# Cross attention: the third pair's k and q copied one head later

### Which function is being tuned?

```python
def cross(q, k, v, attn_mask, Wq, Wk, Wv, Wo, num_heads=16):
    qh, kh, vh = proj_heads(q, Wq), proj_heads(k, Wk), proj_heads(v, Wv)   # 64 features a head
    scores = jnp.einsum('bhqd,bhkd->bhqk', qh, kh) + attn_mask
    probs = jax.nn.softmax(scores, axis=-1)
    ctx = jnp.einsum('bhqk,bhkd->bhqd', probs, vh)
    return jnp.einsum('bse,de->bsd', ctx.transpose(0, 2, 1, 3).reshape(b, s, -1), Wo)
x = x + cross(layernorm(x), ctx_1024, ctx_1024, mask, Wq, Wk, Wv, Wo)
```

### Which lines change?

The third pair's k is copied by ScalarE in step 1, behind the exponentials of the second head, where it was copied in step 0. VectorE takes its low part in step 2, behind the masks of the third head, where it did so in step 1. The third pair's q is projected by TensorE in step 2 instead of 1, copied by ScalarE in step 3 instead of 2, and its low part is taken in step 4 instead of 3. The other pairs stay where they were.

```diff
--- before.py
+++ after.py
@@ -821,6 +821,8 @@
 
         def next_projection(n):
 
+            if n == 1 or n == 2:
+                return (2, 0) if n == 2 else None
             if n % 4 == 1 and n // 4 + 2 < ET:
                 return n // 4 + 2, 0
             if n % 4 == 3 and n // 4 + 3 < ET:
@@ -1057,7 +1059,9 @@
                         act.wait_ge(s["values_ready"], n - 2)
                     act.activation(pt[:, 0, :], T2[0][:], ACT.Copy).then_inc(s["probs_placed_by_scalar"], 1)
 
-                if next_projection(n - 1):
+                if n == 1:
+                    place(2, 1)
+                elif n and next_projection(n - 1):
                     place(*next_projection(n - 1))
                 if n % 4 == 3 and n // 4 < len(SPLIT):
                     i = n // 4
@@ -1141,7 +1145,9 @@
             for n in range(NHD + 3):
                 if n < NHD:
                     masked(n)
-                if n >= 1 and next_projection(n - 2):
+                if n == 2:
+                    place_low(2, 1)
+                elif n > 2 and next_projection(n - 2):
                     place_low(*next_projection(n - 2))
                 if 1 <= n <= NHD and (n - 1) % 2:
                     place(n - 1)
```

### Where does the old version spend its time?

The page is one execution under the profiler, slowest core; times in us unless marked ns, Lnnn a source line. Parts: engine busy times, 40 slices in busy tenths (PEclk is TensorE's granted clock), DMA queues, the critical chain, the costliest instruction groups (busy, mean ns, idle before and its releaser), DMA issues. The chain is left out here.

```text
span 1366.9 us, 25049 instructions
## 1 busy us (share of the span) xinstructions
PE 1235.4 (90%) x8314; PEld 1094.1 (80%) x8314; DVE 919.3 (67%) x2895; ACT 667.5 (49%) x1471; POOL 307.2 (22%) x345
## 2 busy tenths in 40 slices
PE   5879998989999899889998989999896489999997
PEld 4669988957899797679988957899796468888886
DVE  6767767767576787567767766576776875555554
ACT  4636626663565475536627652565474322333232
POOL 2201005140000431300005140000430183333332
PEclk9999999999999999999999999999998589999999
DMA  6025400010551001025400010651701002222221
GB/s 254 1 64 134 112 17 1 1 63 1 128 137 46 17 1 63 1 63 135 113 17 1 2 62 1 140 132 40 292 1 35 9 15 40 40 39 34 38 39 24
DMA packets 45658, 80.35 MB, mean 59 GB/s; under 512 B 8448, under 2 KB 18176, under 8 KB 45024
## 3 DMA queue, kind: packets, MB, share of 16 engines
q1 hardware_dynamic: 37376, 69.19, 18.7%
q0 software_dynamic: 6720, 9.18, 4.1%
q10 hardware_dynamic: 1440, 0.39, 0.1%
HBM read 28.01 MB, written 8.78 MB: 27 GB/s over the span
## 5 line engine op out<-in xcount | busy, mean ns | idle before, releaser
L1051 ACT ACTIVATE b_pp<-b_pp,b_nm 128x256 f32<-128x256 f32 x256 | 116.0, 501 | 70.8 <-DVE b_nm L1089 69.9
L927 PEld LDWEIGHTS bank<-b_va,b_pt 128*128 128x128 f32 x1024 | 130.0, 194 | 4.6
L927 PE MATMUL bank<-b_va,b_pt 128*128 128x65 f32 x1024 | 130.5, 272 | 0.0
L1386 PE MATMUL bank<-c_v,c_pt 128*128 128x68 f32 x768 | 102.2, 269 | 4.2 <-DVE c_pt L1622 3.7
L1386 PEld LDWEIGHTS bank<-c_v,c_pt 128*128 128x128 f32 x768 | 97.2, 191 | 8.0 <-DVE c_pt L1622 7.2
L100 PE MATMUL bank<-e_up_low,e_xh 128*128 x210 | 90.6, 432 | 7.6 <-DVE e_xl L208 6.1
L1089 DVE CUSTOM_DVE_ANT_0 b_pp<-bank,mask 128x256 f32<-128x256 f32 x256 | 97.0, 418 | 0.0
L1924 ACT ACTIVATE e_th<-bank 128x512 f32<-128x512 f32 x35 | 21.0, 601 | 153.8 <-PE bank L102 153.8
L1810 POOL DMA_INDIRECT out<-e_ys,e_ids x35 | 56.4, 1612 | 146.4 <-DVE e_ys L2053 146.3
L1364 PE MATMUL bank<-c_kv,c_qv 128*128 128x128 f32 (+1 forms) x512 | 89.2, 298 | 0.0
L1289 POOL TENSOR_SCALAR c_qv<-c_rot,const 128x512 fp32r<-128x512 f32 x48 | 74.3, 1566 | 64.4 <-ACT c_rot L1502 64.4
(11 more groups left out here) (404 smaller groups left out, 3647.1 us busy)
## 6 DMA issues: line engine op xcount, KB each, us to landing
b_kst<-b_kh SPq DMA_DIRECT2D x128, 128.0 KB, 2.3
k_low_twice<-b_kl SPq DMA_DIRECT2D x128, 128.0 KB, 2.4
b_qst<-b_ql SPq DMA_DIRECT2D x64, 128.0 KB, 2.3
raw_up<-in_w SPq DMA_DIRECT2D x4, 768.0 KB, 10.1
raw_down<-in_w SPq DMA_DIRECT2D x4, 768.0 KB, 12.0
XN<-in_x SPq DMA_DIRECT2D x5, 512.0 KB, 3.3
context<-in_ctxT SPq DMA_DIRECT2D x4, 512.0 KB, 5.3
mask<-in_mask SPq DMA_DIRECT2D x4, 512.0 KB, 5.9
```

Of the source, the lines that this page charges most:

```text
L927: ins = pe.matmul(O2[u % 2][:, at:at + VW], pt[:, n % 2, kt * S + qt * P:kt * S + (qt + 1) * P], va[:, b * QT + kt, 2 * j + hp, :], start= ...
L1051: act.activation(pp[:, n % 3, qt, :], pp[:, n % 3, qt, :], ACT.Exp, bias=nm[:, n % 4, qt:qt + 1], scale=-1.0).then_inc(s["probs_exp"], 1)
L1386: ins = pe.matmul(OB[u % 2][:, at:at + AKV * AVW], pt[:, n % 4, i * P:(i + 1) * P], v[:, b * QT + kt].rearrange("p a b -> p (a b)"), start ...
```

### What were the times without the change?

| | before |
|---|---|
| time, median of 3 executions | 1363.91 us (1363.41 to 1366.41) |
| span of the profiled execution | 1366.9 us, an execution of its own beside the three timed ones |
| TensorE matmul busy | 1235.4 us, 90% |
| VectorE busy | 919.3 us, 67% |
| ScalarE busy | 667.5 us, 49% |
| ScalarE's idle time before `b_kh` copies, releaser "issue" | 6.3 us in 4 times |
| granted clock in the first group, 98 to 101 and 101 to 104 us | 1.00 and 1.00 |
| granted clock, 104 to 107 and 107 to 110 us | 0.53 and 0.90 |
| granted clock, 110 to 120 us | 1.00 |

### Faster or slower?

The kernel now needs 1.3% more time.

The changed kernel took 1381.18 us (median of four executions, 1378.02 to 1383.09), the kernel before 1363.76 us beside it: 1.0127 times as long, with a 95% interval of 1.0111 to 1.0143. It is slower by 17.4 us.

The account below looks back on a forecast made before the run. The prediction took TensorE as the bound from about 107 us, waiting for ScalarE before; losses of 1.4 to 4.5 us per group made 6 to 18 us in four groups, likeliest 9, so 1373 us, range 1366 to 1381.

Parts of the forecast that it names:

- The second head's exponentials run at once, and the second turn comes 2 us earlier: Start of cross attention: exponentials no longer wait behind the k copy; TensorE's second turn moves from 102.9 to about 100.9 us.
- Nothing keeps that gain, because the fifth head's scores wait for the second pair's q; TensorE idles 2.9 us: Before the fifth head's scores: q lands at 105.2 us, the projection filling 2.0 us comes later, TensorE idles about 2.9 us.
- The fourth pair's k projection is held by VectorE's low part, about 2.9 us behind the values: After the second head's values: the projection's bank is freed near 111.3 us at full clock instead of 109.91.
- 1.4 us a group at full clock, 3 with one fall, 4.5 with two: Loss per group of cross attention: 1.4 us, 3 with a clock drop as now, 4.5 with a second one.
- Likeliest 9 us, range up to 1381 us: Total loss over four groups: 6 to 18 us, likeliest 9, giving 1373 us; slower by over 0.2% had chance 0.81.
- The way to the other side: Fourth pair's projection not held, clock stays up, 0.8 us per group kept: 1360.7 us; faster by over 0.2% had 0.10.

### Why the prediction had the mechanism and half the size

The main cause of the 17.4 us is that the third pair's q is projected one step later. With that alone the kernel took 1381.15 us; with only the k copied later it took 1357.45 us, against 1363.53 us before. The later q opens two waits of TensorE in each group, for the second pair's q to land and for VectorE to take the third pair's q low part out of the bank, together 19.6 us in the changed kernel. The k's step alone is a gain of 6.1 us, which the q's step swallows.

- *The second head's exponentials run at once, and the second turn comes 2 us earlier.* Right: ScalarE's wait ahead of the k copy fell from 1.60 to 0.28 us, and TensorE's 1.86 us ahead of the second turn are gone.
- *Nothing keeps that gain, because the fifth head's scores wait for the second pair's q; TensorE idles 2.9 us.* Right: it idled 3.6 us in the first group, 2.9 in each of the others, and 12.3 us in the four. The q projection used to fill that time. With it back in its place the scores start at 105.13 us without a wait.
- *The fourth pair's k projection is held by VectorE's low part, about 2.9 us behind the values.* Right: it started 2.8 us behind them in the first group, and TensorE waited 1.82 us in each group, 7.3 us in all. With the low part taken back ahead of the normalising and masks, this wait fell to 2.6 us and the time to 1374.0 us.
- *1.4 us a group at full clock, 3 with one fall, 4.5 with two.* These come near: against the same group before, the loops grew by 1.5 us with no fall, 3.1 with one, and 4.7 and 5.4 with two.
- *Likeliest 9 us, range up to 1381 us.* Here it failed: the term with the wrong size is the number of falls of the clock. Nine is 2.25 us a group, less than one fall in each, although in the profile before every group had one fall with a shorter wait ahead of it. In the profiled execution of the changed kernel the four groups had two, none, two and one, and grew by 14.8 us, 3.7 a group. At the prediction's own prices one fall in each group is 12 us, and two in each are 18, beyond the 17 us that its range left; the median of 1381.18 us passed the range's end by 0.2 us.

The way to the other side that was named, the fourth pair's projection not held and 0.8 us a group kept, did not come about: that projection was held in all four groups. A gain lay in the k's step alone: 6.1 us by the medians, and 1.9 us a loop in the profiles, where a wait of 1.3 to 1.4 us replaced one of 1.86 and the clock did not fall at all.

Of the 17.4 us between the medians, the two profiles show 14.8 in the four loops (12.3 of waits, about 1.6 of one more fall, 0.9 not divided further). Outside the loops the two profiles agree within 0.5 us (1065.0 and 1064.5 us), so the remaining 2.6 us are not in this pair. The profile before is of a long execution: the span of each other profile is 1.9 us below its execution's time, so its span of 1366.9 us stands for about 1368.8 us, an estimate, above every timed execution of that kernel (1360.68 to 1367.44 us). Of these, the two of 1360.7 and 1360.9 us had a mean granted clock of 0.968, and those of 1367.1 to 1367.4 us had 0.961, as the profile has. So a fall in every group, which the prediction's prices start from, was seen in a long execution of the kernel before, and its median execution probably had fewer. The timed executions were not traced, so this is not shown.

### What carries over to other kernels?

When a wait is taken away ahead of an engine that works in order, look at what the next operand's landing allows, and at what work filled the time until then: here moving that filler behind the landing opened 12.3 us of waits, where the waits taken away were 7.3. Moving a producer one step later moves every consumer that reuses its bank, so count the steps between one use of the bank and the next: here they fell from two steps to one, with VectorE's normalising and masks in between, and TensorE waited 7.3 us for the bank. Price a new wait of TensorE at its length and at the clock behind it, by the fall that the same place already shows.

### What did the runs show of the hardware?

The clock falls not by the length of a wait alone. In the changed kernel the second group had waits of 2.85 and 1.82 us and a mean clock of 1.00, and the third had 2.95 and 1.82 us and 0.96. These are the second group's lines, with matmuls of 512 columns at 0.39 us behind both waits:

```profile
369.50 0.38 PE L902 MATMUL bank<-k_low_twice,b_qst 128*128 128x256 f32 x1 [2.85 <-DMA b_qst<-b_ql]
...
370.74 0.39 PE L101 MATMUL bank<-uh,wq_low 128*128 128x512 f32 x1
...
375.69 0.50 PE L100 MATMUL bank<-context_low,wk_high 128*128 128x512 f32 x1 [1.82 <-DVE b_ql L208]
376.03 0.39 PE L101 MATMUL bank<-context_high,wk_low 128*128 128x512 f32 x1
```

The Trainium skill (TensorE: Matmul & The Clock Gate, Part 1: The HAM clock gate) says that TensorE's clock is halved after idle time, and that the number of slow matmuls varies between runs of one kernel. The trace agrees with the halving: in the falls matmuls of 512 columns followed each other at 0.43 us, and elsewhere at 0.23 us. It shows the varying between groups of one execution: the same instructions had two, none, two and one falls. With fifteen matmuls a group put into the two waits, about 4 us of them, all four loops ran at a clock of 1.00 and were 6.3 us shorter together in the profiles; the medians differ by 2.7 us.

The second pair's ten moves follow one another on SyncE's queue, from 98.41 to 104.64 us in the changed kernel, about 0.6 us apart. The q's two moves are the last of them, and their landing ended the wait of 3.61 us.
